# The first and the last group of heads of every attention in two steps of 128 queries

**Profile.** How to read it: one execution, slowest core, us unless ns; L and a number is a source line. 1 busy time by engine, 2 the same in 40 slices (tenths; PEclk the granted TensorE clock), 3 DMA queues, 4 the chain that set the end, 5 groups by cost and what they waited for, 6 DMA issues and landing times. The chain is left out here.

```text
span 1286.7 us, 17648 instructions; the slowest of 8 cores (1264.7 to 1286.7 us)
## 1 busy us (share of the span) xinstructions
PE 956.1 (74%) x6414; PEld 473.1 (37%) x6414; DVE 782.9 (61%) x1214; ACT 686.6 (53%) x1280; POOL 153.2 (12%) x380
## 2 busy tenths in 40 slices
PE   6546897583666776767667864849999975899997
PEld 5334775231443222223222242412444433244443
DVE  3444202432667999999999023529877712887770
ACT  0333122351545676666666942533887873387776
POOL 4010010111654000000000001101000000100000
PEclk9967865575667899898999975867999987799999
DMA  3797500303894012011101113111141221114100
GB/s 90 168 159 196 110 3 15 104 25 98 125 136 81 1 34 60 6 29 35 29 1 30 29 32 99 43 42 41 36 94 36 59 59 41 41 35 94 35 2 9
DMA packets 75211, 76.05 MB, mean 59 GB/s; under 512 B 10215, under 2 KB 66679, under 8 KB 72983
## 3 DMA queue, kind: packets, MB, share of 16 engines
q1 hardware_dynamic: 75126, 74.93, 26.9%
HBM read 51.62 MB, written 23.09 MB: 58 GB/s over the span
## 5 line engine op out<-in xcount | busy, mean ns | idle before, releaser
L962 ACT ACTIVATE cross_probs<-cross_st_ps,cross_exp_bias 128x512 f32<-128x512 f32 (+1 forms) x624 | 409.3, 695 | 62.4 <-PE cross_st_ps L848 60.9
L1041 DVE TENSOR_REDUCE cross_partial<-cross_s_ps 128x1 f32<-128x512 f32 (+1 forms) x416 | 259.1, 664 | 65.0 <-PE cross_s_ps L831 63.3
L831 PE MATMUL cross_s_ps<-ks_cross,qs_cross 128*128 128x512 bf16 (+1 forms) x768 | 232.5, 371 | 86.7 <-DVE cross_rest L1031 59.1
L848 PE MATMUL cross_st_ps<-qs_cross,ks_cross 128*128 128x256 bf16 (+1 forms) x1248 | 241.1, 281 | 12.7 <-ACT cross_probs L962 6.5
L868 PE MATMUL cross_pv_ps<-cross_probs,cross_v_pad 128*32 128x256 f32 (+1 forms) x2496 | 204.2, 400 | 14.4 <-issue 13.5
L950 ACT ACTIVATE cross_below<-cross_st_ps 128x512 bf16<-128x512 f32 (+1 forms) x208 | 127.4, 613 | 102.8 <-PE cross_st_ps L848 102.6
L848 PEld LDWEIGHTS cross_st_ps<-qs_cross,ks_cross 128*128 128x128 bf16 (+1 forms) x1248 | 108.8, 101 | 131.1 <-ACT cross_probs L962 52.8
L831 PEld LDWEIGHTS cross_s_ps<-ks_cross,qs_cross 128*128 128x128 bf16 x768 | 68.0, 102 | 228.9 <-DVE cross_partial L1041 81.8
L1027 DVE MAX8 cross_top_a<-cross_s_ps 128x8 f32<-128x1601 f32 x64 | 116.4, 1819 | 43.5 <-PE cross_s_ps L831 43.3
L1019 DVE MAX8 cross_top_b<-cross_rest 128x8 f32<-128x1601 f32 x64 | 116.3, 1819 | 0.0
L1031 DVE MATCH_REPLACE8 cross_rest<-cross_top_a,cross_s_ps 128x1601 f32<-128x1601 f32 x64 | 116.2, 1816 | 0.0
(11 more groups left out here) (264 smaller groups left out, 1052.5 us busy)
## 6 DMA issues: line engine op xcount, KB each, us to landing
ks_cross<-k_cross SPq DMA_DIRECT2D x72, 300.2 KB
cross_v_nat<-v_cross SPq DMA_DIRECT2D x6, 768.0 KB
k_cross<-w_first_sb SPq DMA_DIRECT2D x24, 192.0 KB
qs_cross<-q_parts SPq DMA_DIRECT2D x24, 150.0 KB, 6.9
q_parts<-cross_q_parts SPq DMA_DIRECT2D x18, 192.0 KB, 2.2
v_cross<-w_mod_sb SPq DMA_DIRECT2D x24, 128.0 KB
qs_self<-q_parts SPq DMA_DIRECT2D x16, 150.0 KB, 2.7
k_cross<-ctx_parts SPq DMA_DIRECT2D x6, 384.0 KB, 7.8
```

What stands on the lines that cost most here:

```text
L831: last = pe.matmul(s_ps[:, at:at + c1 - c0], qs[g][:, h, qt * 128:qt * 128 + 128], ks[g][:, h, c0:c1], start=True, stop=True)
L848: last = pe.matmul(bank("unit", s, u)[0:size[c], i * nq * 128:(i + 1) * nq * 128], ks[g][:, h, c * 128:c * 128 + size[c]], qs[g][:, h, q0 ...
L962: act.activation(probs[0:n, at_chunk % P_RING, p0:p0 + BANK], bank("unit", s, u)[0:n, :], ACT.Exp, bias=exp_bias[0:n, :]).then_inc(p_ready, 1)
L1041: dve.tensor_reduce(out, s_ps[:, at:at + k * width].rearrange("p (k n) -> p k n", k=k), AX.X, ALU.max, negate=True).then_inc(s_free, 1)
```

**Old kernel.**

- Time, median of 3 runs: 1279.07 us (1273.68 to 1295.18)
- Span of the profiled execution, slowest core: 1286.7 us
- Spans of the eight cores: 1264.7 to 1286.7 us
- TensorE matmul busy: 956.1 us (74%)
- VectorE busy: 782.9 us (61%)
- ScalarE busy: 686.6 us (53%)
- GpSimd busy: 153.2 us (12%)
- 1115 to 1160 us (third cross attention): TensorE 43.67, VectorE 37.01, ScalarE 36.61 of 45 us
- 500 to 600 us (top-16 cross attention): TensorE 71.54, VectorE 97.79, ScalarE 66.22 of 100 us

**Task.**

```python
# self attention of layer L2 (L1's has windows of 64, shifted by 32)
attn = jax.nn.softmax(jnp.einsum('bhnd,bhsd->bhns', q, k) * SCALE, axis=-1)
o = jnp.einsum('bhns,bhsd->bhnd', attn, v)
# cross attention of L1: only the 16 largest scores of a query count
top_s, top_i = jax.lax.top_k(scores, TOPK)
attn = jax.nn.softmax(top_s, axis=-1)
o = jnp.einsum('bhqk,bhqkd->bqhd', attn, vg).reshape(B, L, C)
# cross attention of L2 and L3: all 1601 keys
attn = jax.nn.softmax(scores, axis=-1)
out = jnp.einsum('bhqk,bkhd->bqhd', attn, v)
```

**Change tried.** The list of steps gets ten entries in place of eight. The first group of the first batch item and the last group of the second are each given as two steps of one tile of 128 queries; the other six stay whole. The pace table stays as it is.

```diff
 def attention_steps():
 
-    return [(b, g, 0, QT) for b in range(B) for g in range(QUADS)]
+    whole = [(b, g, 0, QT) for b in range(B) for g in range(QUADS)]
+    (b0, g0, *_), (b1, g1, *_) = whole[0], whole[-1]
+    return ([(b0, g0, qt, 1) for qt in range(QT)] + whole[1:-1] + [(b1, g1, qt, 1) for qt in range(QT)])
```

**Forecast.** TensorE was taken to limit the second and third cross attention, VectorE the first. Costs of 15 us and about 2 us, less about 7 us of waits, gave about +10 us: 1289 us, range 1277 to 1302 us.

**Effect.** Change in run time: +2.1%.

The changed kernel took 1309.33 us (median of 4 runs) beside 1284.94 us for the kernel before: 1.0208 times as long, interval 1.0108 to 1.0308. The ratios leave out executions like the one of 1322.67 us, in which the cores of one die ran at a lower granted clock (0.83) than the others, so they are not quite the quotients of the medians. The predicted 1289 us and the top of the range, 1302 us, were both too low.

A forecast was written before the change was run, and what follows sets the result against it.

The forecast's parts named there:

- The lead-in would not shorten: Start and end of an attention: 34 fills still precede the first unit and 34 units follow the last fill, no gain.
- The score products would be free: Score products on TensorE in the second and third cross attention: smaller products with their weight loads should cost nothing.
- PV at 0.36 us a batch, 3.7 us an attention: Second and third cross attention: PV takes 0.36 us twice, not 0.57 us; 0.14 us a chunk, 26 chunks, 3.7 us.
- Waits at the accumulator, 3.8 us an attention: Second and third cross attention: two new 0.66 us waits for the accumulator copy, 0.8 us more in three places.
- The top-16 attention pays about 2 us: First cross attention: held by VectorE, it pays about 2 us for half steps.
- About 7 us come back from the waits for shift rows: Cross and self attentions: shift-row waits (3.4 and 22.8 us) lose the divided groups' share, about 7 us.

**Why the prediction was wrong.**

**The main cause.** The change made the kernel 22.1 us slower (1299.69 against 1277.61 us on one chip), and more than half of that has one cause. In the second and third cross attention TensorE is the limit, and half steps (128 queries in place of 256) make twice as many batches of the products with the values (PV) in the divided groups: 127 in place of 103 an attention. Each further batch costs about 0.24 us beside its products, 5.8 us an attention. These two attentions grew by 8.5 and 9.2 us (182.8 to 191.3 and 182.4 to 191.6). With the change undone in them alone the kernel took 1289.20 us beside 1287.57 us before, a ratio of 1.0008. With the half steps kept, but the PV products of two chunks made as one batch (104 batches), they took 184.8 and 184.9 us, and the kernel 1281.35 us beside 1277.61 us: the same small products, and most of the loss gone. Putting only the first PV of each half step but the first one unit later, which gives the accumulator's copy as much room as the pairs do but leaves 20 batches more (124), left them at 189.7 and 189.6 us; that is 4.9 and 4.7 us for 20 batches. Beside the batches, TensorE's waits for the accumulator grew by 1.7 us (5.4 to 7.2 us in each of the two), and the first exponential came 0.4 and 0.5 us later. About 1 us of the 8.5 and 9.2 us wasn't told apart.

**The lead-in would not shorten: right.** The pace table counts units, and as many fills precede the first unit as before. From the first reduction to the first exponential the second cross attention took 20.4 us before and 20.8 us after. In the top-16 attention the same stretch took 95 to 105 us in the traces, with whole steps and with half ones, so it tells nothing.

**The score products would be free: right.** With the PV products of two chunks in one batch, two half units took 1.56 us with 128-column score products, and a whole chunk 1.55 us before with 256-column ones.

**PV at 0.36 us a batch, 3.7 us an attention: mis-sized.** The forecast held a PV batch with half the columns at 0.36 us and charged only the 0.14 us of it that it took as fixed. The 0.36 us was measured to the digit, and the fixed time was close (0.15 us), though no row stood behind it, so that is partly luck. What was missed stands ahead of the batch: from the last score products to PV it takes 0.09 us longer than those products need. The kernel before had this pause too (0.31 us from score products to PV, 0.22 us to the next fill), inside the 1.55 us of a chunk that the forecast read as free of pauses. A chunk therefore cost 0.25 us more, 1.80 against 1.55 us, and not 0.14 us. The two halves of PV a unit apart, in whole steps, made 4.8 and 4.4 us of it (22 batches more); the two halves in one batch made nothing (183.0 and 182.2 us). TensorE changes there from products with 128 weight columns in bf16 to products with 32 in float32, and back. The Trainium skill, "TensorEngine Tiling (Array Packing)", section "Key Properties", says that a change of tiling mode, as against one of tile, drains TensorE. The trace agrees in that a pause of 0.09 us stands ahead of each PV batch, where the tiles change from 128x128 to 128x32, and in that the cost goes with the number of such changes and not with the number of products. Whether the tiling or the data type is behind it wasn't separated.

**Waits at the accumulator, 3.8 us an attention: the mechanism right, the size too high.** The forecast had two new waits of 0.66 us and 0.8 us more in three places. Waits do grow there, to 0.99, 1.21 and 0.99 us in the third cross attention of core 3. But TensorE's waits of over 0.2 us before a PV batch sum to 5.4 us before and 7.2 us after, 1.7 us more. One unit of room for the first PV gave 1.6 and 2.0 us back, of which 0.8 us are shorter waits (6.4 us were left) and most of the rest are three batches that it saved.

**The top-16 attention pays about 2 us: too low.** It was put down as held by VectorE. That holds until VectorE has its last fill; the last group runs after it, at ScalarE's pace, and there each wait of TensorE for the accumulator stops ScalarE too. The last group grew from 24.4 to 28.9 us. The timeline of ScalarE in the changed kernel (core 3), at the change from one half step to the other:

```profile
722.37 0.79 ACT L964 ACTIVATE cross_probs<-cross_st_ps,cross_exp_bias 128x512 f32<-128x512 f32 x1
722.94 0.38 ACT L973 ACTIVATE cross_o_t<-cross_pv_ps 128x128 f32<-128x128 f32 x1
724.65 0.60 ACT L952 ACTIVATE cross_below<-cross_st_ps 128x512 bf16<-128x512 f32 x1 [1.32 <-PE cross_st_ps L850]
```

TensorE in the same stretch:

```profile
721.58 0.39 PE L859 MATMUL cross_st_ps<-cross_below,neg_ident_bf_sb 128*128 128x512 bf16 x1
723.42 0.65 PE L870 MATMUL cross_pv_ps<-cross_probs,cross_v_pad 128*32 128x128 f32 x8 [1.46 <-issue]
724.00 0.61 PE L850 MATMUL cross_st_ps<-qs_cross,ks_cross 128*128 128x128 bf16 x4
```

ScalarE stands still for 1.32 us, since TensorE's next score products (724.00) are behind a PV (723.42) that waits for this very copy, which ends at 723.32. The wait has a second price. Right behind it the granted clock of TensorE fell from 1.0 to 0.5 (2.4 to 1.2 GHz) for 3.4 us (723.5 to 726.9): the batch of eight held TensorE for 0.58 us (723.42 to 724.00) in place of 0.36 us. In its last group every core has one or two such stretches of 3.4 us, in both traces of the changed kernel and in the one with whole steps in the two other cross attentions; no core has one in the traces of whole steps or of a later first PV. How much of the 4.5 us is the pause and how much the clock wasn't separated. With that PV one unit later the last group took 25.9 us: both are gone, and with them 3.0 of the 4.5 us.

**About 7 us come back from the waits for shift rows: this step failed.** The waits did shrink, from 22.8 to 15.0 us in the self attentions, but others grew in their place. These are the idle times around the self score bank in the changed kernel, by what ended them; before, GpSimd's `self_shift_parts` ended 8.7 us of them and the DMA 22.8:

```profile
its engine sat idle before it (us, times) until:
  PE self_st_ps L850: 28.7, 40
  POOL self_shift_parts L776: 22.1, 20
  PE self_st_ps L880: 18.2, 18
  DMA qs_self<-self_shift_rows: 15.0, 20
```

The 22.8 us were also counted twice. The rows by shape put 9.0 us on the matmul queue and 13.8 us on the weight loads ahead of them, and both wait for the same rows at the same time: together they cover 13.9 us before, and 9.6 us after. What the self attentions gained in all is 0.2 and 1.4 us in the first trace of the changed kernel and 2.5 and 1.1 us in the second, at higher granted clocks than before (0.86 and 0.90 against 0.80, and 0.91 twice against 0.87), so part of it is the clock's; whether half steps raise the clock isn't shown. At a clock of 0.88 the first took 47.1 us with half steps, and 47.7 and 48.0 us with whole ones in two other runs. The second took 47.4 us with half steps and a clock of 0.88; with whole steps and 0.87, 48.0 us. That makes some 1.2 to 1.5 us in both.

**The sum.** The forecast had 15 us from two cross attentions, 2 us from the top-16 attention, and 7 us back. Measured were 17.7 us, 4.5 us in the last group of the top-16 attention, and 1.6 us back in the first trace: 20.6 us, near the 22.1 us of the closer comparison. Of the 10.6 us between this and the forecast of 10 us, 5.4 are the gain that never came, 2.7 the two cross attentions and 2.5 the top-16 attention. Within the two cross attentions a miss upward (batches at 5.8 us, not 3.7) and one downward (waits at 1.7 us, not 3.8) nearly cancel, so that the 15 us came closer than its parts. From 1279.07 us the stages alone lead to 1299.7 us, within the range of 1277 to 1302 us. The measured 1309.33 us also have in them that the kernel before took 1284.94 us in that comparison, 5.9 us above the start of the forecast, and 3.8 us that no stage shows.

**What to carry to other kernels.**

Count the changes between kinds of matmul, not only instructions and columns: on an engine that is the limit, small products are cheap when they stand together, and the same products scattered cost a fixed sum each time, which a busy time per instruction doesn't show. Read it from start to start across the whole period of a unit. Before a wait in a list is booked as a gain, look whether two queues of one engine report the same wait and what would end the idle time next. Where work in flight is paced by counts of units, a cut that makes steps shorter also shortens the room between an accumulator's copy and its next use.

**What the runs showed of the hardware that was not expected.**

- Sixteen float32 products of 128 columns, in four groups of 32 weight columns, hold TensorE for 0.57 us, as eight of 256 columns do; eight of 128 columns hold it for 0.36 us.
- Going from bf16 score products to such a PV batch adds a pause of about 0.09 us that the profile puts down to nothing. With the batch's own 0.15 us, that is 0.24 us a batch; 20 batches fewer took 4.9 and 4.7 us from two attentions.
- A pause of TensorE of 1.46 us in the last group of the top-16 attention was followed by 3.4 us at a granted clock of 0.5; in the traces of whole steps and of a later first PV, with pauses of 0.5 to 0.8 us there, the clock stayed at 1.0.
- At 2.4 GHz (granted clock 1.0), bf16 products of 128 columns, each with a load of 128x128 weights, go as fast as products of 256 columns with half the loads: a fill and its score products take 0.45 us with the first (1108.47 to 1108.92, half steps with two chunks to a batch) and 0.45 us with the second (1106.00 to 1106.45, whole steps).
